# First cross attention in halves of the batch, its query projection as seven block products

## The edit

The stage is walked in two halves of two groups each, so that its eight weight sets are loaded twice (16 sets), and the freed half of the context's place in `HT` holds sums of input blocks. The query projection of a task, before four heads of four matmuls with 512 columns, becomes seven block products q0 to q6 of four matmuls with 256 columns on sums of weight blocks and input blocks, which GpSimd makes. VectorE adds the products up, the rotary embedding is applied to the four results, and the parts of A are dealt out anew: q0 and q1 before the first half of C, q2 between the halves, the key product k after the second half, then q3 to q6 and the value product v. D of the task before now stands ahead of B.

```diff
-PARTS = {CROSS0: [[("q", 0)], [("k", 0)], [("q", 1), ("q", 2), ("q", 3), ("v", 0)]],
+PARTS = {CROSS0: [[("q", 0), ("q", 1)], [("q", 2)], [("k", 0)],
+                  [("q", 3), ("q", 4), ("q", 5), ("q", 6), ("v", 0)]],
          CROSS1: [[("q", 0)], [("q", 1), ("k", 0)], [("k", 1), ("q", 2)], [("v", i) for i in range(4)]]}
-STAGES = [(0, HD16, 1), (1, CROSS0, 8), (2, "ffn0", FSETS), (3, HD16, 1), (4, CROSS1, 8), (5, "ffn1", FSETS)]
+STAGES = [(0, HD16, 1), (1, CROSS0, 16), (2, "ffn0", FSETS), (3, HD16, 1), (4, CROSS1, 8), (5, "ffn1", FSETS)]
...
+            elif what == "q":
+                readers = (("act",), ("dve",), ("act", "dve"), ("dve",), ("dve",), ("dve",), ("dve",))[i]
...
-            if task.kind == CROSS0 and what != "v":
+            if task.kind == CROSS0 and (what == "k" or what == "q" and i in (2, 4, 5, 6)):
...
+            elif kind == CROSS0:
+                tasks[stage] = [Task(stage=stage, kind=kind, group=2 * half + t, sub=s, wset=wset + 8 * half + s,
+                                     last_set=s == 7, first=(half == 0 and s == 0 and t == 0))
+                                for half in range(2) for s in range(8) for t in range(2)]
...
             self.turn(u)
+            if n:
+                self.output(c[n - 1], list(range(TILES)))
             if n + 1 < len(c):
                 self.scores(c[n + 1].units[0])
             else:
                 self.add("FC")
             if n:
-                self.output(c[n - 1], list(range(TILES)))
                 self.finish_norm()
+            if n == 2:
+                self.turn_norms(0)
             self.turn_norms(1)
             if n + 2 < len(c):
                 self.project(c[n + 2], 0)
             if n + 2 < len(c):
                 self.project(c[n + 2], 1)
             self.values(u, 1)
+            if n + 2 < len(c):
+                self.project(c[n + 2], 2)
             if n:
                 self.after(c[n - 1])
             if n + 2 < len(c):
-                self.project(c[n + 2], 2)
+                self.project(c[n + 2], 3)
...
+        def q_sums(n):
+            if n == 0:
+                return [SUM[:, k] for k in range(4)]
+            flat = (VR[:, 0, 512:1024], VR[:, 1, 512:1024], PT[:, 1, 0:512], PT[:, 1, 512:1024])
+            return [b.rearrange("p (c n) -> p c n", c=2) for b in flat]
+        def q_blocks(wq):
+            return [wq[:, 2 * r:2 * r + 2, c * 256:(c + 1) * 256] for c in range(2) for r in range(2)]
+        def cross_sums(group):
+            at = 2 * GT + group % 2 * GT
+            return HT[:, :, at:at + GT].rearrange("p k (c n) -> p k c n", c=2)
+        def q_part(c, h):
+            return QT[:, 4 * h:4 * h + 4, 2 * c:2 * c + 2, :]
+        Q_DONE = {2: (0, 0), 4: (1, 1), 5: (1, 0), 6: (0, 1)}
...
+                if st.kind == "MASK":
+                    sp.wait_ge(full["pp"], hd_tasks[-1].quarters[-1].kv.n + 1)
+                    load_set(2)
+                if st.kind == "A" and st.task.kind == CROSS0 and st.part == 3 and st.task.group % 2:
+                    sp.wait_ge(full["pp"], st.items[-1][2].n + 1)
+                    if st.task.wset + 2 in cross0_sets:
+                        load_set(st.task.wset + 2)
+                    if st.task.last_set and not st.task.last_group:
+                        for c in range(KC):
+                            sp.dma_start(HT[:, c, 0:2 * GT], ctx_T[c * P:(c + 1) * P, 2 * GT:TOK]).then_inc(s_ctx, 16)
...
-                    load_set(done + 2)
+                    load_set(done + 2, output=done + 2 in cross0_sets)
...
+            def query_weight_sums(wset):
+                n = wset - first_set
+                a11, a12, a21, a22 = q_blocks(weights(CROSS0, wset)[0])
+                t = q_sums(n)
+                pool.wait_ge(s_w[wset % 2], loaded[wset])
+                pool.tensor_tensor(t[0], a21, a22, ALU.add).then_inc(s_qsum, 1)
+                pool.wait_ge(s_qsum, 4 * n + 1)
+                pool.tensor_tensor(t[1], t[0], a11, ALU.subtract).then_inc(s_qsum, 1)
+                pool.tensor_tensor(t[2], a11, a21, ALU.subtract).then_inc(s_qsum, 1)
+                pool.wait_ge(s_qsum, 4 * n + 2)
+                pool.tensor_tensor(t[3], a12, t[1], ALU.subtract).then_inc(s_qsum, 1)
+            def input_sum(group, k):
+                b11, b12, b21, b22 = x_blocks(group)
+                t = cross_sums(group)
+                if k in (1, 3):
+                    pool.wait_ge(s_xbs, 4 * group + (1 if k == 1 else 2))
+                a, b = ((b12, b11), (b22, t[:, 0]), (b22, b12), (b21, t[:, 1]))[k]
+                pool.tensor_tensor(t[:, k], a, b, ALU.subtract).then_inc(s_xbs, 1)
...
+                    if st.part == 3 and task.group % 2 and task.wset + 1 in cross0_sets:
+                        pool.wait_ge(full["pp"], st.items[3][2].n + 1)
+                        if task.wset == first_set:
+                            pool.wait_ge(s_amask, 1)
+                            pool.wait_ge(s_vbd, hd_tasks[-1].last_kbd + 1)
+                        query_weight_sums(task.wset + 1)
+                    if st.part == 3 and task.last_set and task.group < 2:
+                        pool.wait_ge(full["pp"], st.items[3][2].n + 1)
+                        pool.wait_ge(by_act["tr"], plan.turned[task.group + 2].tr[-1].act)
+                        for k in range(4):
+                            input_sum(task.group + 2, k)
...
+                        if task.kind == CROSS0 and what == "q" and i in (4, 5, 6):
+                            act.wait_ge(by_dve["pp"], u.dve)
+                            act.wait_ge(s_rope, r - 1)
+                            src = q_part(*Q_DONE[i])
+                            sw = SW[:, r % 2, :].rearrange("p (b j s) -> p b j s", b=4, j=2)
+                            act.activation(sw[0:64], src[64:P], ACT.Copy)
+                            act.activation(sw[64:P], src[0:64], ACT.Copy).then_inc(s_qswap, 1)
+                            continue
...
+                        if task.kind == CROSS0 and what == "q" and i == 0:
+                            act.activation(q_part(1, 0), block_of(ps[:, :]), ACT.Copy).then_inc(by_act["pp"], 1)
+                        elif task.kind == CROSS0 and what == "q":
+                            if r >= 2:
+                                act.wait_ge(s_rope, r - 1)
+                            src = block_of(ps[:, :])
+                            sw = SW[:, r % 2, :].rearrange("p (b j s) -> p b j s", b=4, j=2)
+                            act.activation(sw[0:64], src[64:P], ACT.Copy)
+                            act.activation(sw[64:P], src[0:64], ACT.Copy).then_inc(by_act["pp"], 1)
+                        elif r is not None:
...
+                    def times_cos(i):
+                        part = q_part(*Q_DONE[i])
+                        dve.wait_ge(s_qswap, 3 * (task.n - cross0_first) + i - 3)
+                        dve.tensor_tensor(part, part, half_table(cosT, task.group, Q_DONE[i][1]), ALU.mult).then_inc(s_qcos, 1)
...
+                        if task.kind == CROSS0 and what == "q" and i != 2:
+                            c21, c12, c22 = q_part(1, 0), q_part(0, 1), q_part(1, 1)
+                            dst, other = {1: (c12, c21), 3: (c22, c12), 4: (c22, c22), 5: (c21, c12), 6: (c12, c12)}[i]
+                            dve.wait_ge(full["pp"], u.n + 1)
+                            if i == 1:
+                                dve.wait_ge(by_act["pp"], st.items[0][2].act)
+                            else:
+                                dve.wait_ge(by_dve["pp"], u.dve - 1)
+                            dve.tensor_tensor(dst, other, block_of(ps[:, :]), ALU.add).then_inc(by_dve["pp"], 1)
+                            if i >= 5:
+                                times_cos(i - 1)
+                            if i == 6:
+                                times_cos(6)
+                            continue
...
+                        n = task.wset - first_set
+                        a11, a12, a21, a22 = q_blocks(wq)
+                        b11, b12, b21, b22 = x_blocks(task.group)
+                        s, t = q_sums(n), cross_sums(task.group)
+                        pairs = ((a11, b11), (s[1], t[:, 1]), (a12, b21), (s[2], t[:, 2]), (s[0], t[:, 0]),
+                                 (a22, t[:, 3]), (s[3], b22))
...
+                        if what == "q" and task.kind == CROSS0:
+                            if i in (1, 3):
+                                pe.wait_ge(s_qsum, 4 * n + (2 if i == 1 else 4))
+                                pe.wait_ge(s_xbs, 4 * task.group + (2 if i == 1 else 4))
+                            a, b = pairs[i]
+                            fresh = i not in (2, 5, 6)
+                            for j in range(2):
+                                for c in range(2):
+                                    ins = pe.matmul(ps[:, j * 256:(j + 1) * 256], a[:, c, j * P:(j + 1) * P], b[:, c, :],
```

(116 more changed lines are left out.)

15 lines of the change are left out of this document (8 added, 7 removed).

## The computation

```python
x = _layernorm(x + _L0_attn_ref(x, ...))
x = _layernorm(x + _L0_xattn_ref(x, ctx, ctx, pos, mask, Wq, Wk, Wv, Wo))   # this one
x = _layernorm(x + _L0_ffn_ref(x, ...))
...
def _L0_xattn_ref(query, key, value, position_ids, src_mask, Wq, Wk, Wv, Wo):
    H, KVH, D = (32, 8, 128)
    q = (query @ Wq).reshape(nb, q_len, H, D).transpose(0, 2, 1, 3)
    k = (key @ Wk).reshape(nb, q_len, KVH, D).transpose(0, 2, 1, 3)
    v = (value @ Wv).reshape(nb, q_len, KVH, D).transpose(0, 2, 1, 3)
    q = q * cos + _rotate_half(q) * sin
    k = k * cos + _rotate_half(k) * sin
    k = jnp.repeat(k, GROUPS, axis=1)
    v = jnp.repeat(v, GROUPS, axis=1)
    scores = jnp.einsum('bhqd,bhkd->bhqk', q, k) / jnp.sqrt(jnp.float32(D))
    scores = jnp.where(mask == 0, jnp.float32(-1000000000.0), scores)
    attn = jax.nn.softmax(scores, axis=-1)
    x = jnp.einsum('bhqk,bhkd->bhqd', attn, v)
    return x.transpose(0, 2, 1, 3).reshape(nb, q_len, H * D) @ Wo
```

## Where the time went without the edit

| | before |
|---|---|
| median of 3 runs | 3580.55 us (3580.19 to 3581.21) |
| the profiled execution | 3582.57 us, span 3580.8 us |
| TensorE matmul busy | 3460.8 us, 97% of the span |
| VectorE busy | 2088.7 us, 58% |
| ScalarE busy | 1136.6 us, 32% |
| GpSimd busy | 1147.8 us, 32% |
| the chain that ended last | TensorE 89%, VectorE 7%, issue 2% |
| granted TensorE clock, mean | 0.988 |

### Its profile

One profiled execution on the slowest core, in us unless ns is written; L12 is line 12 of the kernel. 1 busy time (PEld: TensorE's weight loads), 2 busy tenths in 40 slices (PEclk: granted clock), 3 DMA queues, 4 the chain that ended last, 5 costly groups with the idle time before them and its releaser, 6 DMA issues.

```text
span 3580.8 us, 43559 instructions
## 1 busy us (share of the span) xinstructions
PE 3460.8 (97%) x15948; PEld 2313.5 (65%) x15976; DVE 2088.7 (58%) x3587; ACT 1136.6 (32%) x2075; POOL 1147.8 (32%) x1188
## 2 busy tenths in 40 slices
PE   7999999999999999988999889999999999999997
PEld 5665667766776677666888766665665565555554
DVE  6784444444444444455777878744454336888875
ACT  3443322222222222222111134424343334444430
POOL 4555343434344443433233345510011101121211
PEclk9999999999999999999999999999999999999999
DMA  5001000000000000000000200011010000111101
GB/s 187 30 1 42 1 30 1 30 1 30 1 30 30 1 30 1 13 16 1 24 13 24 54 26 13 1 50 37 18 37 21 26 18 24 36 47 36 48 18 47
DMA packets 88943, 97.93 MB, mean 27 GB/s; under 512 B 24448, under 2 KB 63744, under 8 KB 88096
## 3 DMA queue, kind: packets, MB, share of 16 engines
q1 hardware_dynamic: 88736, 95.14, 8.7%
HBM read 90.94 MB, written 4.19 MB: 27 GB/s over the span
## 4 chain that ended last, share of the span: by engine, by line
PE 89%; DVE 7%; issue 2%; ACT 1%; POOL 1%; DMA 0%; SPq 0%; DVEq 0%; POOLq 0%; another core or an unknown queue 0%; ACTq 0%
PE pp L1812 37%; PE ou L1969 11%; PE ou L1812 6%; PE sc L1812 5%; PE ou L2093 5%; PE pp L2013 5%; PE ou L2062 5%; PE sc L1895 3%; PE tr L1913 3%; PE ou L1930 2%; PE ou L1948 2%; PE sc L1902 1%; PE sc L1884 1%; DVE small L1703 1%; DVE X L1713 1%
## 5 line engine op out<-in xcount | busy, mean ns | idle before, releaser
L1812 PE MATMUL pp<-HT,W 128*128 128x512 f32 (+1 forms) x3392 | 1096.7, 477 | 21.4 <-DMA W<-hd_v 10.1
L1812 PEld LDWEIGHTS pp<-HT,W 128*128 128x128 f32 x3392 | 544.1, 193 | 474.4 <-issue 459.8
L1081 POOL TENSOR_TENSOR E<-E,small 128x512 f32<-128x512 f32 x256 | 264.6, 1055 | 1073.1 <-DVE small L1487 1073.1
L1053 POOL TENSOR_TENSOR SW<-SW,AUX 128x512 f32<-128x512 f32 x160 | 203.9, 1274 | 381.7 <-ACT SW L1218 381.6
L1217 ACT ACTIVATE SW<-pp 64x512 f32<-64x512 f32 x160 | 95.2, 595 | 656.8 <-PE pp L1812 656.7
L1812 PE MATMUL ou<-W,OT 128*128 128x512 f32 x640 | 285.4, 593 | 0.6 <-ACT OT L1369 0.6
L1223 ACT ACTIVATE E<-E 128x512 f32<-128x512 f32 x256 | 160.2, 629 | 376.6 <-DVE E L1596 375.4
L1536 DVE TENSOR_TENSOR QT<-pp,AUX 128x512 f32<-128x512 f32 x128 | 88.1, 689 | 304.8 <-ACT SW L1218 304.8
L1812 PEld LDWEIGHTS pp<-W,HT 128*128 128x128 f32 x1792 | 234.2, 191 | 16.3 <-issue 15.8
L1812 PE MATMUL pp<-W,HT 128*128 128x128 f32 (+1 forms) x1792 | 237.8, 290 | 0.0
L1594 DVE TENSOR_REDUCE small<-sc 128x8 f32<-128x512 f32 (+1 forms) x256 | 175.9, 687 | 89.4 <-PE sc L1884 43.7
(11 more groups left out here) (203 smaller groups left out, 5537.9 us busy)
## 6 DMA issues: line engine op xcount, KB each, us to landing
W<-cross_q SPq DMA_DIRECT2D x8, 1024.0 KB, 5.5
W<-cross_o SPq DMA_DIRECT2D x8, 1024.0 KB, 8.5
W<-cross_q SPq DMA_DIRECT2D x8, 768.0 KB, 4.8
W<-cross_o SPq DMA_DIRECT2D x8, 768.0 KB, 7.3
X<-x_tok SPq DMA_DIRECT2D x4, 1024.0 KB, 14.9
HT<-ctx_T SPq DMA_DIRECT2D x4, 1024.0 KB, 15.7
HT<-ctx_T SPq DMA_DIRECT2D x16, 256.0 KB, 5.0
out<-X SPq DMA_DIRECT2D x4, 1024.0 KB, 4.3
```

The source lines that it names most:

```text
L1053: pool.tensor_tensor(sw3, sw3, sinv, ALU.mult).then_inc(s_swsin, 1)
L1081: pool.tensor_tensor(e3, e3, rinv[:, n % 4, 0:blocks].unsqueeze(2).to_broadcast([P, blocks, 512 // blocks]), ALU.mult).then_inc(s_prob, 1)
L1812: ins = pe.matmul(ps, lhsT, rhs, start=i == 0, stop=i == len(pairs) - 1)
```

## On the chip

Run time went up by 0.61%.

| | before | after |
|---|---|---|
| median | 3580.88 us (4 runs) | 3604.39 us (4 runs, 3600.87 to 3606.78) |
| ratio to before | | 1.0061, 95% interval 1.0048 to 1.0074 |
| the profiled execution | 3582.57 us, span 3580.8 us | 3606.78 us, span 3605.0 us |
| TensorE matmul busy | 3460.8 us | 3434.6 us |
| VectorE / ScalarE / GpSimd busy | 2088.7 / 1136.6 / 1147.8 us | 2284.0 / 1158.1 / 1317.6 us |

A forecast was written before the change was run, and what follows sets the result against it. The prediction took TensorE, never idle in this stage, as the bound. From 3580.5 us it took 57 for the shorter products and added 19 for waits and 3 for reload and first sums: 3545 us, range 3522 to 3566.

The forecast's parts named there:

- Other costs of the change: In the changed stage: one reload of context at the half and the first sums may cost some 3 us.
- The rest of the added work: Per task, VectorE's five sums and three cosine products, about 0.7 us each, and GpSimd's weight sums fit into half-idle engines.
- A wait of some 0.6 us a turn: Before q4, TensorE waits for VectorE to free the key product's bank: some 0.6 us a task, 19 us in all.
- Seven products of 1.73 us: Query projection: seven block products take 12.11 us against four heads' 13.88, removing 1.77 us a task, 57 us over 32 tasks.
- The strongest way to the other side: TensorE waits 0.75 us at three banks each turn as VectorE and GpSimd slow each other: about 3598 us; chance of slower 0.11.

## Afterwards

### Why the prediction was wrong

The prediction was 3545 us, 35 us faster; measured were 3604.39 us, 23.5 us slower, outside the range of 3522 to 3566 us. The product's gain was real, though smaller than forecast. Two causes outweighed it, each of which a run took away or cut down: the layer norms that the halves put in the middle of the stage, and the place of q0 right behind a softmax.

- **Other costs of the change, one reload of context and the first sums, put at 3 us: the step that failed most.** Walking the stage in halves alone, with the plain query projection, took 3601.7 us, 18.5 us more than the kernel before beside it. The norms of the first two of the four token groups now fall among full turns; before, this held for one group, in the last full turn. Their held sums and statistics (6.3 us of VectorE a group in the kernel after: 3.44 + 2.47 + 0.36) and their normalising hold up bank readers, and TensorE stopped for 3.3 to 3.9 us at four places in the kernel with halves alone, with slow matmuls behind each. Moving the statistics behind the last products of a task's projections, in the changed kernel, moved the wait, 4.66 us long at either place, from the query products to the output projection and left the time at 3603.0 us. With ScalarE's copy of the first query product taken first (next point), cutting this norm to 8 columns a tile took the time from 3585.3 to 3567.2 us, that is, from 2 us above to 15 us below the kernel before beside each. The same cut in the kernel with halves alone left 8.0 us of the 18.5. The prediction looked for the halves' cost at the context's reload, and no matmul of the stage waited for that or for the doubled weight loads.

- **The rest of the added work fits into engines that are less than half busy: wrong in its order, not in its amount.** With the output projection of the task before moved ahead of the scores (B), the first query product q0 follows the scores at once. ScalarE is 32% busy, but its copy of q0 stood behind the two exponentials of those scores, and in every second turn, when GpSimd sums output weights and VectorE's masking takes 1.5 instead of 0.7 us, the third product q2 waited 0.82 us for it. At the start of the stage that copy cost one wait of 7.7 us, and a copy of transposed inputs in the same place 4.4 us. With ScalarE's copies taken ahead of the exponentials, and nothing else changed, the kernel took 3585.3 us, 2 us over the kernel before beside it, where the change as it stood was 23.5 us over.

- **A wait of some 0.6 us a turn for the bank of the key product k: right, a little smaller.** It measured up to 0.47 us, 31 times, and 14.1 us in all; the forecast was 19 us.

- **Seven products of 1.73 us, 12.11 us a task: too small.** They took 12.67 us, as products next to another kind of product took 1.78 to 1.92 us; the four heads had taken 3.52 + 10.41 = 13.93 us. The gain was 1.26 us a task, not 1.77, which is 16 us less over 32 tasks.

- **The strongest way to the other side, three banks instead of one in each turn: not what happened.** That VectorE and GpSimd slow each other was right and had its part in the second wait of every second turn, but the turns still fell from 39.80 us to 38.85 and 39.71 us. The loss came from single places at the start, in the middle and at the end of the stage.

With the copies first and this norm cut, the kernel ran in 3567.2 us, 15 us faster than the one before. The 22 us from there to the forecast are not each isolated by a run. The products' size accounts for about 16. Two waits that were much shorter before are left: 3.4 us before a block of scores near the start of the stage (0.4 us was the longest) and 4.8 us for ScalarE's copy of the attention output at its end (1.3 us was the longest). A wait of 3.1 us at the start had its like, 2.9 us, in the kernel before. With the norm of two groups mostly left out, 3567.2 us is a bound for the cause and no version of the kernel.

### What to carry to other kernels

When a stage is cut into halves, look for everything that stood mostly at its end, here the layer norm, and price it where the engine that bounds the stage is full. When a step is moved, follow each in-order engine through the new order: an engine at 32% can still stand behind a softmax at the one moment that counts. A price for a product taken from a row of uninterrupted products, here 1.73 us, can be too low where the new products are spread among others, here 1.73 to 1.92 us.

### What the runs showed of the hardware

Behind most of TensorE's waits of some 3 us and more the granted clock fell from 1.00 (2.4 GHz) as far as 0.50 (1.2 GHz): behind the 3.4 us wait near the start of the stage TensorE worked for 8 us at 0.50, and the scores took 6.88 us to the next start instead of 3.52. The length of the wait alone did not decide it: in the kernel before TensorE waited 3.32 us for VectorE near the stage's end and worked on at 1.00, while in the kernel with halves alone a wait of 3.32 us for the same work was followed by 4.6 us at 0.67 on the mean, and a wait of 2.96 us, with the norm cut there, by 3.3 us at 0.51. The waits of 0.46 and 0.82 us left no such mark: between 500 and 950 us the clock stayed at 1.00. The Trainium skill (TensorE: Matmul & The Clock Gate, "What's actually happening") says that a gate lets through a share of the clock's pulses by how busy TensorE has lately been; the rows with the lowered clock agree.

VectorE and GpSimd slowed each other. One of VectorE's four sums of the attention output took 1.75 us beside a GpSimd addition that took 1.59 instead of 1.27 us, the other three 0.68 to 0.76 us; the masking copy took 1.48 and 1.54 us beside GpSimd's weight sums and 0.70 us alone. The Trainium skill (SBUF — State Buffer, "Who interferes with whom") says that a VectorE instruction with two inputs in SBUF contends with a GpSimd instruction that reads SBUF; the sum, which reads two such inputs, agrees.
